# Evicting every transposed attention probability tile on VectorE instead of alternating ScalarE and VectorE

## The edit

A single predicate tells which engine evicts unit n. It was true for odd n, and it is now true for all 16 x NQ units, those of both passes. ScalarE's eviction function returns at once for every unit, and VectorE's places in the order of its program stay as they are.

```diff
 def p_by_dve(R, n):
 
-    return n % 2 == 1
+    return n < 16 * R.NQ
```

## The computation

```python
q, k = _apply_rotary(q, cos, sin), _apply_rotary(k, cos, sin)
valid = (k_pos > q_pos - 1024) & (k_pos <= q_pos)
attn = jnp.einsum('bhqd,bhkd->bhqk', q, k) * scale
attn = jax.nn.softmax(jnp.where(valid, attn, neg), axis=-1)
out = jnp.einsum('bhqk,bhkd->bhqd', attn, v)
...
x = x + 0.5 * ffn(layernorm(x))
x = x + (out @ wo)                 # on layernorm(x)
x = x + 0.5 * ffn(layernorm(x))
```

## Where the time went without the edit

| what | value |
|---|---|
| median of 3 runs | 1688.5 us (1667.62 to 1730.67) |
| profiled execution's own time | 1667.68 us |
| its span, slowest core (core 2) | 1666.1 us |
| spans of the 8 cores | 1657.7 to 1666.1 us |
| TensorE matmul busy | 1544.5 us (93%) |
| VectorE busy | 1047.4 us (63%) |
| ScalarE busy | 855.3 us (51%) |
| GpSimd busy | 388.5 us (23%) |
| chain that ended last | TensorE 82%, issue 5%, ScalarE 4%, VectorE 4%, DMA 4% |

### Its profile

One profiled execution on the slowest core, in us unless ns is written; L12 is line 12 of the kernel. 1 busy time (PEld: TensorE's weight loads), 2 busy tenths in 40 slices (PEclk: granted clock), 3 DMA queues, 4 the chain that ended last, 5 costly groups with the idle time before them and its releaser, 6 DMA issues.

```text
span 1666.1 us, 51374 instructions; the slowest of 8 cores (1657.7 to 1666.1 us)
## 1 busy us (share of the span) xinstructions
PE 1544.5 (93%) x18162; PEld 1161.5 (70%) x18308; DVE 1047.4 (63%) x2007; ACT 855.3 (51%) x1737; POOL 388.5 (23%) x765
## 2 busy tenths in 40 slices
PE   4799999999999898999999999969999999999996
PEld 2447987777877855999988998845555555555563
DVE  5634765654665512667778887745666777777764
ACT  3322232332332233566766666665666766766752
POOL 5000012222121111111134333441111333333320
PEclk9899999999999999999999999969999999999998
DMA  9999136445441466222212121463333333333223
GB/s 202 199 193 179 63 93 140 111 107 142 109 114 66 145 241 210 85 82 78 69 58 72 52 72 51 131 205 90 105 121 105 98 105 101 99 102 110 79 90 104
DMA packets 93533, 190.65 MB, mean 114 GB/s; under 512 B 14480, under 2 KB 48784, under 8 KB 90976
## 3 DMA queue, kind: packets, MB, share of 16 engines
q0 software_dynamic: 52432, 110.06, 25.9%
q1 hardware_dynamic: 40848, 77.20, 15.4%
HBM read 156.25 MB, written 65.60 MB: 133 GB/s over the span
## 4 chain that ended last, share of the span: by engine, by line
PE 82%; issue 5%; ACT 4%; DVE 4%; DMA 4%; ACTq 0%; another core or an unknown queue 0%; DVEq 0%; SPq 0%; POOLq 0%
PE ps_all L690 15%; PE ps_all L554 15%; PE ps_all L864 12%; PE ps_all L567 12%; PE ps_all L804 6%; PE ps_all L752 6%; PE ps_all L788 6%; PE ps_all L507 2%; DMA xu<-x_ext 2%; DMA xu<-wq 1%; ACT work L1569 1%; PE ps_all L477 1%; PE ps_all L817 1%; PE ps_all L899 1%; PE ps_all L464 1%
## 5 line engine op out<-in xcount | busy, mean ns | idle before, releaser
L1241 DVE TENSOR_REDUCE nm<-ps_all 128x1 f32<-128x1024 f32 (+7 forms) x288 | 292.6, 1016 | 106.8 <-PE ps_all L763 89.5
L1569 ACT ACTIVATE work<-ps_all,nm 128x1024 bf16<-128x1024 f32 (+7 forms) x288 | 273.7, 950 | 69.7 <-DVE nm L1241 64.6
L864 PE MATMUL ps_all<-w,work 128*128 128x512 bf16 x1074 | 281.4, 380 | 4.2 <-issue 0.3
L554 PE MATMUL ps_all<-work,w 128*128 128x128 bf16 x4608 | 271.4, 220 | 2.3 <-ACT work L1416 0.7
L554 PEld LDWEIGHTS ps_all<-work,w 128*128 128x128 bf16 x4608 | 264.8, 99 | 4.0 <-issue 0.2
L567 PE MATMUL ps_all<-w,work 128*128 128x512 bf16 x1128 | 254.2, 381 | 8.7 <-ACT work L1442 3.8
L1589 ACT ACTIVATE work<-ps_all 128x1024 bf16<-128x1024 bf16 (+7 forms) x144 | 123.6, 858 | 177.0 <-PE ps_all L804 177.0
L567 PEld LDWEIGHTS ps_all<-w,work 128*128 128x128 bf16 x1152 | 112.6, 98 | 143.1 <-issue 12.8
L690 PE MATMUL ps_all<-work,w 128*128 128x128 bf16 x3072 | 201.6, 220 | 1.3 <-ACT work L1434 1.3
L690 PEld LDWEIGHTS ps_all<-work,w 128*128 128x128 bf16 x3072 | 180.3, 98 | 7.5 <-issue 1.9
L804 PE MATMUL ps_all<-id_sb,work 128*128 128x128 bf16 x1856 | 152.4, 220 | 15.2 <-ACT work L1569 14.5
(11 more groups left out here) (108 smaller groups left out, 2092.5 us busy)
## 6 DMA issues: line engine op xcount, KB each, us to landing
tab<-x_ext SPq DMA_DIRECT2D x72, 256.0 KB, 3.6
y<-work POOLq DMA_DIRECT2D x64, 256.0 KB, 3.5
xu<-x_ext SPq DMA_DIRECT2D x15, 1024.0 KB, 8.5
xu<-wq SPq DMA_DIRECT2D x13, 1024.0 KB, 8.0
w<-kT_s POOLq DMA_DIRECT2D x36, 256.0 KB, 3.2
w<-v_s POOLq DMA_DIRECT2D x36, 256.0 KB, 3.7
w<-wv POOLq DMA_DIRECT2D x16, 512.0 KB, 53.3
w<-wk POOLq DMA_DIRECT2D x16, 512.0 KB, 89.4
```

Of the source, the lines that this page charges most:

```text
L554: i = e.matmul(K.bank(kv_bank(r), hh * 128, hh * 128 + 128), K.w(K.w1, qd, c)[:, hh * 128:hh * 128 + 128], K.unT[t % G][:, c * 128:(c + 1) ...
L864: m = e.matmul(K.bank(5 + g % 2), K.oT[i % 2][:, c * 128:(c + 1) * 128], K.w(K.w1, qd, c), start=(c == 0), stop=False)
L1241: e.reduce_max(K.nm[:, n % 4:n % 4 + 1], reg[:, 0:128 * len(kv)], axis=AX, negate=True).then_inc(S.a_max, 1)
L1569: e.activation(K.p[n % 3][:, 0:w], K.ps[:, (n % 2) * 1024:(n % 2) * 1024 + w], AF.Exp, bias=K.nm[:, n % 4:n % 4 + 1], accum_out=K.sums[:, ...
```

## A guess before measuring

The prediction took TensorE to bound both attention phases. It added about 16 us of delay in B1 and 16 us in B2 to 1667.7 us, forecasting 1700 us, range 1674 to 1732.

## Measured

Run time went up by 1.8%.

| | before | after |
|---|---|---|
| ratio of the times, 95% interval | 1 | 1.0176 (1.0121 to 1.0231) |
| an undisturbed execution | 1667.68 us | 1694.09 us |
| span of core 4 (18 query tiles) | 1662.8 us | 1686.5 us |
| span of core 5 (14 query tiles) | 1661.8 us | 1695.6 us |

The kernel became slower by about 30 us; the interval reaches past 2%, so on which side of 2% the slowdown lies is open. The median over all executions of the new kernel, 1777.32 us, contains executions, the profiled one among them, in which one die ran at a lower clock, so the traces are compared on cores 4 and 5 of the other die.

A forecast was written before the change was run, and what follows sets the result against it.

The forecast's parts named there:

- TensorE bounds both passes, and ScalarE's free time gives nothing back: Both attention phases: TensorE's matmul is busy 330.72 of 340 us, so ScalarE's gained idle time was set at nothing.
- The copy is shorter on VectorE but later: Both phases: evictions up to 1.024 us on ScalarE become copies up to 0.681 us on VectorE, behind the next row maximum.
- The delay of 0.4 us per pair in B1, 16 us: B1: scores start 0.4 us late for VectorE's copy, recurring over 40 pairs of full tiles, about 16 us.
- 0.9 us per query tile in B2, 16 us: B2: two more copies of some 0.6 us in VectorE's crowded stretch, about 0.9 us later per tile, 16 us over 18.
- The sum: Whole kernel: 1667.7 us plus 32 us of delays gives 1700 us.
- The prediction's case for a larger loss: Cores with 14 full tiles pay 56 x 0.4 us in B1, 14 x 1.8 us in B2: 1715 us, slower by over 2%.

## Looking back

### Why the prediction was right, and where its sum was off

Main cause: in B1, the attention pass beside the Q projection, VectorE's copy of an even unit stands behind the row maximum of the next unit in its program. The scores two units on wait for that copy, VectorE waits for those scores, and this loop lasts 7.24 to 7.45 us per pair of units where TensorE alone needs 6.63 to 6.85 us. TensorE loses 0.5 to 0.6 us per pair before the scores, and B1 grows from 433.7 to 454.1 us on a core of 18 tiles and from 379.5 to 408.6 us on one of 14. With the change in this pass alone the kernel took 1.014 times as long, of 1.0176 for both.

- TensorE bounds both passes, and ScalarE's free time gives nothing back: right in B1, where ScalarE's busy time fell by 53 us and its wait for the maximum rose from 42.2 to 158.8 us. In B2 TensorE's waits for an exponential stayed alike too (13.0 us before, 12.5 us after on the core of 18 tiles).
- The copy is shorter on VectorE but later: right. It takes 0.68 us there and 1.02 us on ScalarE. The Trainium skill, page "VectorE: DVE Perf Modes", section on the TRN2 errata, gives 120 cycles plus elements over the mode's factor at 0.96 GHz for a copy from PSUM on VectorE, and 172 plus elements over that factor at 1.2 GHz on ScalarE; an estimate by it, with factor 2 for VectorE and 1 for ScalarE, is 0.66 and 1.00 us, and the trace agrees with both (the section names the factors 2 and 4, and 1 for ScalarE is chosen because it fits). The shorter duration did not help, because the copy had to stand behind the maximum: in one pair after the change its transposes had ended at 1001.82 us, and the copy began 1.53 us later, at 1003.35 us. The Trainium skill, page "PSUM — Partial Sum Buffer", section "Engine vs sequencer instructions", says that VectorE's queue is strictly first in, first out. The trace agrees: the copy, ready since 1001.82 us, starts only 0.09 us before the recorded end of the maximum (1003.44 us).
- The delay of 0.4 us per pair in B1, 16 us: right in mechanism, too small. The shortest loop came out at 7.24 us, 0.4 us above the pair of TensorE that the prediction read. The term mis-sized is mainly TensorE's own pair: the one read, of 6.85 us, contains four transposes of attention output, and the pairs without them take 6.63 us. In pairs with the transposes the loop in turn is longer than 7.24 us, so they lose more than 0.4 us too: four pairs on the core of 18 tiles took 29.28 us instead of 26.95, 0.58 us each. By the starts of the row maxima, 9 of the 10 full tiles took 263.2 us instead of 243.0 there, 0.56 us per pair, and the 8 narrower tiles 169.3 us instead of 168.8: these do pay little, as forecast. Over the whole pass, 20.4 us over 40 pairs of full tiles is 0.51 us, and 29.1 us over 56 pairs on the core of 14 tiles is 0.52 us.
- 0.9 us per query tile in B2, 16 us: too large. On the core of 18 tiles it was 3.9 us, on the core of 14 tiles 7.0 us, and with the change in this pass alone the kernel took 1.004 times as long (1.0003 to 1.0078). The crowded stretch, from head 3 to head 7 of a full tile, did grow by 0.75 us, near the forecast; the rest of the tile did not grow, as VectorE still waits there for the scores, 1.58 us at the first head (2.24 us before). The term mis-sized is mainly the number of tiles: the prediction multiplied by all 18, though it had said of B1 that narrower tiles pay little. By the starts of the row maxima on the core of 18 tiles, 9 of the 10 full tiles took 292.3 us instead of 286.1, 0.69 us each, and the 8 narrower ones 189.9 us instead of 192.2. Why the narrower ones became shorter was not isolated; with the change in B1 alone, which leaves B2 as it was, they took 191.1 us.
- The sum: 32 us forecast, some 24 to 34 us measured per core. Two errors of opposite sign, one in each pass, partly cancelled, so that the sum came this close is in part luck. The prediction's case for a larger loss said that the cores of 14 full tiles pay more, 22.4 us in B1 and 25.2 us in B2. Such a core did pay more than the core of 18 tiles and ended after it, but by B1 (29.1 us), with 7.0 us from B2.

That VectorE is simply too busy was tested and falls: an instruction of the same 0.68 us at the same place, for which nothing waits, left the kernel at 0.9994 times its time (0.9977 to 1.0011) with the same 351 us of VectorE's work in B1. With the full change and a loop 0.5 us shorter, as one of the four instructions of Q's rotary embedding was left out, B1 took 431.4 us on the core of 18 tiles and the kernel 1.0031 times as long. The copies and their reads of PSUM were the same there, so they are not the cause by themselves. Placing the copy ahead of the maximum did not mend it (1.0148): the exponential then came late, and the transposes waited 18.4 us for it.

### What to carry to other kernels

Before work moves to an engine, follow the loop of hand-backs that it joins: add up, in program order, everything that engine does between receiving a buffer and giving it back, with each wait for the other engine, and compare that with the bounding engine's own period. Busy share does not show it: the same 33 us of added VectorE work cost 20 us or under 2 us of the stage, depending on whether anyone waited for its end. When the period is read, take several periods: the one read here held 0.22 us of occasional work, and the loss was forecast at 0.4 us per pair where 0.5 to 0.6 us were paid. And count only the steps that are crowded: here the narrower tiles paid nothing.

### What the runs showed that was not expected

The wait named in the view of waits was smaller than the loss: 15.2 us of B1's 20.4 us on the core of 18 tiles. At one such place TensorE's idle time was named as 0.46 us, while the scores started 0.62 us later behind the matmul ahead of them than before the change; the idle time is counted from the recorded end of that matmul, and before the change the scores had started 0.17 us ahead of that end, an overlap that the wait takes away as well. And moving one 0.68 us copy across a 1.2 us reduction moved the wait from one of TensorE's steps (the scores) to another (the transposes), at three quarters of the cost in full tiles: on the core of 18 tiles 9 of them took 258.1 us of B1, against 263.2 with the change and 243.0 before. There B1 as a whole gained little (451.8 us against 454.1), as its narrower tiles now paid 2 us more; on the core of 14 full tiles it took 401.1 us against 408.6.
